# A new order of TensorE's work in the tiles of an encoder attention, one wait less per unit, and a reordered small self attention

### Which function is being tuned?

```python
B, T, Q, D, H, HD = 8, 1444, 100, 128, 16, 8
def _mha(xq, xkv, w_in, b_in, w_out, b_out, bias):
    q, k, v = ...                              # (B, H, T, HD)
    scores = jnp.einsum('bhqd,bhkd->bhqk', q, k) / jnp.sqrt(hd)
    scores = scores + bias[None]
    attn = jax.nn.softmax(scores, axis=-1)
    out = jnp.einsum('bhqk,bhkd->bhqd', attn, v)
    return out.transpose(0, 2, 1, 3).reshape(Bq, Tq, D) @ w_out.T + b_out
x = src                                        # encoder, 1444 tokens per batch
x = x + _mha(_ln(x, ...), _ln(x, ...), ..., eb)
x = x + ffn(_ln(x, ...)); memory = x
y = tgt                                        # decoder, 100 tokens per batch
yn = _ln(y, ...)
y = y + _mha(yn, yn, ..., sb)                  # causal self attention
y = y + _mha(_ln(y, ...), memory, ..., cb)
y = y + ffn(_ln(y, ...))
```

### What does the change do?

In the encoder attention a tile's order becomes: bank, bank, score half, bank, value product of the tile before, score half. The end of a unit has no wait for TensorE's own product any more, and GpSimd's loads wait for `copied` (ScalarE's copy of the unit's result) instead of `unit_done`. In the decoder's self attention the batches are unrolled; the turn of the probabilities goes through two banks in four rounds of four heads; the transposition of a batch's result is issued in the next batch, after its second round, and ScalarE copies it; the value bias is added once when the values are formed; keys and values are read in place, with no copies by GpSimd. The load of the target is issued at the start of the context phase.

```diff
-A_BEHIND = (0, 2)
+A_BEHIND = 1
...
-                wait_alone(pool, unit_done, u + 1, passed["pool"])
+                wait_alone(pool, copied, u + 1, passed["pool"])
...
                     for c in range(NE):
                         if with_b:
                             exponents(u, j, t, c)
-                        if ahead and c in A_BEHIND:
-                            first_pass(va, ja, ta, A_BEHIND.index(c))
+                        if ahead and c == A_BEHIND:
+                            first_pass(va, ja, ta, 0)
                     if with_b:
                         if t > 0:
                             multiply(u, j, t - 1)
                         elif with_last:
-                            finish(u - 1, (j - 1) % SLOTS)
-
-            def finish(u, j):
-
-                multiply(u, j, NT - 1)
-                pe.wait_ge(multiplied, u * NT + NT + 2)
-                pe.sem_inc(unit_done, 1)
+                            multiply(u - 1, (j - 1) % SLOTS, NT - 1)
+                    if ahead:
+                        first_pass(va, ja, ta, 1)
...
+            for i in range(NB):
+                sp.dma_start(m.y[:, i, :], m.inputs["tgt"][:, HW * i:HW * i + HW]).then_inc(m.y_in, 16)
...
-            def step(b, i, ahead):
-                if ahead:
-                    scores(b + 1, 1 - i)
-
-                pe.wait_ge(expd, b + 1 + LEAD)
-                for r in range(2):
-                    pe.wait_ge(turned_out, b * 2 + r + LEAD)
-                    for h in range(8):
-                        last = nc.tensor.transpose(bank[0:Q, 4 + h // 4, Q * (h % 4):Q * (h % 4) + Q], probss[i][:, 8 * r + h, :], m.ident[0:Q, 0:Q])
-                    last.then_inc(turned_mm, 1)
...
+            def turn(b, r):
+
+                n = b * 4 + r
+                if n >= 2:
+                    pe.wait_ge(turned_out, n - 1)
+                for h in range(4):
+                    last = nc.tensor.transpose(bank[0:Q, 4 + r % 2, Q * h:Q * h + Q], probss[b % 2][:, 4 * r + h, :], m.ident[0:Q, 0:Q])
+                last.then_inc(turned_mm, 1)
+
+            def turn_back(b):
+
+                pe.wait_ge(scaled, b + 1)
+                if b:
+                    pe.wait_ge(att_out, b)
+                nc.tensor.transpose(bank[:, 7, 0:Q], out[:, :], m.ident[0:Q, 0:Q]).then_inc(back, 1)
...
+            scores(0)
+            for b in range(B):
+                if b + 1 < B:
+                    scores(b + 1)
+                pe.wait_ge(expd, b + 1)
+                for r in range(4):
+                    turn(b, r)
+                    if b and r == 1:
+                        turn_back(b - 1)
+                average(b)
+            turn_back(B - 1)
...
-                nc.vector.tensor_copy(v[:, 4 * i:4 * i + 4, :].rearrange("p b x -> p (b x)"), bank[0:Q, i, :]).then_inc(v_out, 1)
+                nc.vector.tensor_tensor(v[:, 4 * i:4 * i + 4, :], bank[0:Q, i, :].rearrange("p (b x) -> p b x", b=4), m.row("s_bv")[0:Q, :].unsqueeze(1).to_broadcast([Q, 4, D]), ALU.add).then_inc(v_out, 1)
```

More of the change, by code:

```diff
@@ L544, in attention_phase @@
         multiplied = sem("a_multiplied")
-        unit_done = sem("a_unit_done")
         copied = sem("a_copied")
@@ L649, in store @@
                 i = j % 2
-                wait_alone(sp, copied, u + 2, passed["sp"])
+                wait_alone(sp, copied, u + 1 + SLOTS, passed["sp"])
                 for q in range(NQ):
@@ L741, in _ @@
             pe.sem_inc(multiplied, 2)
-            pe.sem_inc(unit_done, SLOTS)
             pe.wait_ge(constants_in, 16 * (2 * SLOTS + 1))
@@ L777, in multiply @@
                     pe.wait_ge(padded, u + 1)
-                    pe.wait_ge(copied, u + 1)
+                    pe.wait_ge(copied, u + SLOTS)
                 for q in range(NQ):
@@ L823, in _ @@
             unit(NU, NU % SLOTS, with_next=False, with_a=False)
-            finish(NU - 1, (NU - 1) % SLOTS)
+            multiply(NU - 1, (NU - 1) % SLOTS, NT - 1)
         @block.scalar
@@ L828, in _ @@
             act.sem_inc(exp_out, NE)
-            act.sem_inc(copied, 1)
+            act.sem_inc(copied, SLOTS)
             for i in range(2):
@@ L1198, in target_self_phase @@
         x = m.cross
-        qhs, kbs, vbs, probss = ([sb(f"{n}{i}", shape) for i in range(2)] for n, shape in (
-            ("qh", [128, H, Q]), ("kb", [128, Q]), ("vb", [Q, D]), ("probs", [Q, H, Q])))
+        qhs, probss = ([sb(f"{n}{i}", shape) for i in range(2)] for n, shape in (("qh", [128, H, Q]), ("probs", [Q, H, Q])))
         turned = sb("turned", [Q, H, Q])
         top, total = sb("top", [Q, H]), sb("total", [Q, H])
-        out, biased = sb("o", [Q, D]), sb("biased", [Q, D])
+        out = sb("o", [Q, D])
         bank = ctx.enter_context(nc.psum_tensor("s_bank", [128, 8, 512], fp32))
@@ L1206, in target_self_phase @@
         n2 = Norm(nc, ctx, m, "n2", "d_n2s", "d_n2b", like=n1)
[L1207 to L1211, removed]
+        (const_in, masked, q_mm, k_mm, v_mm, q_out, k_out, v_out, gathered, scored, biased_s, topped, shifted, expd, summed,
+         inverted, turned_mm, turned_out, averaged, scaled, back, att_out, proj, y_out, cq_mm, cq_out) = (sem(n) for n in (
+             "const_in", "masked", "q_mm", "k_mm", "v_mm", "q_out", "k_out", "v_out", "gathered", "scored", "biased_s", "topped", "shifted", "expd", "summed",
+             "inverted", "turned_mm", "turned_out", "averaged", "scaled", "back", "att_out", "proj", "y_out", "cq_mm", "cq_out"))
         block = ctx.enter_context(nc.Block())
         mean_ps, var_ps = [bank[:, i, :] for i in (0, 1)], [bank[:, i, :] for i in (2, 3)]
[L1215 to L1221, removed]
         @block.sync
         def _(sp):
-            for i in range(NB):
-                sp.dma_start(m.y[:, i, :], m.inputs["tgt"][:, HW * i:HW * i + HW]).then_inc(y_in, 16)
             sp.dma_start(bias[:, :, :], bass.AP(m.inputs["self_line"].tensor, Q - 1, [[2 * Q - 1, Q], [Q * 2 * Q, H], [1, Q]])).then_inc(const_in, 16)
@@ L1268, in _ @@
         def _(pe):
[L1269 to L1272, removed]
+            pe.wait_ge(m.y_in, 32)
             n1.tensor(pe, m.y, None, mean_ps, var_ps)
@@ L1285, in _, with scores @@
             pe.wait_ge(k_out, 2)
-            def scores(b, i):
-                pe.wait_ge(gathered, b * 3 + 3 + LEAD)
-                pe.wait_ge(biased_s, b * 4 + LEAD)
+            def scores(b):
+                pe.wait_ge(gathered, b + 1)
+                if b:
+                    pe.wait_ge(biased_s, b * 4)
                 for h in range(H):
-                    last = nc.tensor.matmul(bank[0:Q, h // 4, Q * (h % 4):Q * (h % 4) + Q], qhs[i][:, h, :], kbs[i][:, :], start=True, stop=True)
+                    last = nc.tensor.matmul(bank[0:Q, h // 4, Q * (h % 4):Q * (h % 4) + Q], qhs[b % 2][:, h, :], k[:, b, :], start=True, stop=True)
@@ L1293, in scores @@
                     if h % 4 == 3:
                         last.then_inc(scored, 1)
-            def step(b, i, ahead):
-                if ahead:
-                    scores(b + 1, 1 - i)
-                pe.wait_ge(expd, b + 1 + LEAD)
-                for r in range(2):
-                    pe.wait_ge(turned_out, b * 2 + r + LEAD)
-                    for h in range(8):
-                        last = nc.tensor.transpose(bank[0:Q, 4 + h // 4, Q * (h % 4):Q * (h % 4) + Q], probss[i][:, 8 * r + h, :], m.ident[0:Q, 0:Q])
-                    last.then_inc(turned_mm, 1)
-                pe.wait_ge(turned_out, b * 2 + 2 + LEAD)
-                pe.wait_ge(scaled, b + LEAD)
+            def turn(b, r):
[5 more added lines that the diff above has]
+                last.then_inc(turned_mm, 1)
@@ L1308, in step, with average @@
+            def turn_back(b):
+                pe.wait_ge(scaled, b + 1)
+                if b:
+                    pe.wait_ge(att_out, b)
+                nc.tensor.transpose(bank[:, 7, 0:Q], out[:, :], m.ident[0:Q, 0:Q]).then_inc(back, 1)
+            def average(b):
+                pe.wait_ge(turned_out, b * 4 + 4)
+                if b:
+                    pe.wait_ge(scaled, b)
                 for h in range(H):
-                    last = nc.tensor.matmul(bank[0:Q, 6, HD * h:HD * h + HD], turned[:, h, :], vbs[i][:, HD * h:HD * h + HD], start=True, stop=True)
+                    last = nc.tensor.matmul(bank[0:Q, 6, HD * h:HD * h + HD], turned[:, h, :], v[:, b, HD * h:HD * h + HD], start=True, stop=True)
@@ L1318, in _ @@
+            turn_back(B - 1)
+            pe.wait_ge(att_out, B)
             for i in range(NB):
@@ L1326, in _ @@
         def _(pool):
-            for s in (gathered,):
-                pool.sem_inc(s, LEAD)
             n1.gpsimd(pool)
             pool.wait_ge(q_out, 2)
-            pool.wait_ge(k_out, 2)
-            pool.wait_ge(v_out, 2)
             def gather(b):
[L1336 to L1340, removed]
+                if b >= 2:
+                    pool.wait_ge(scored, b * 4 - 4)
```

(70 more changed lines are left out.)

### Where does the old version spend its time?

How to read it: one execution, slowest core, us unless ns; L and a number is a source line. 1 busy time by engine, 2 the same in 40 slices (tenths; PEclk the granted TensorE clock), 3 DMA queues, 4 the chain that set the end, 5 groups by cost and what they waited for, 6 DMA issues and landing times. The chain is left out here.

```text
span 4637.0 us, 186208 instructions
## 1 busy us (share of the span) xinstructions
PE 4242.3 (91%) x70882; PEld 2660.2 (57%) x70882; DVE 3546.0 (76%) x7490; ACT 2892.4 (62%) x5440; POOL 1341.8 (29%) x2280
## 2 busy tenths in 40 slices
PE   5669999999999999999999999999978876799968
PEld 1236666666666666666666666666644435434446
DVE  6669999999999999999999999899842226577422
ACT  2337777777777777777777777777753431144422
POOL 5733232332323323233232332323212214100000
PEclk7779999999999999999999999999989996599978
DMA  5631112111121121111111121111123322111012
GB/s 151 163 85 46 45 43 52 39 46 49 43 52 37 48 49 43 48 39 49 46 46 45 42 49 46 42 48 40 33 86 104 123 72 63 38 28 39 10 43 67
DMA packets 204081, 259.57 MB, mean 56 GB/s; under 512 B 120970, under 2 KB 162362, under 8 KB 203069
## 3 DMA queue, kind: packets, MB, share of 16 engines
q0 software_dynamic: 90816, 144.62, 12.1%
q1 hardware_dynamic: 112502, 103.86, 8.3%
HBM read 183.82 MB, written 61.86 MB: 53 GB/s over the span
## 5 line engine op out<-in xcount | busy, mean ns | idle before, releaser
L699 DVE CUSTOM_DVE_ANT_0 a_ps<-a_ps,strip 121x722 f32<-121x722 f32 (+1 forms) x3072 | 2745.8, 929 | 275.0 <-PE a_ps L751 138.5
L840 ACT ACTIVATE probs<-b_ps 121x482 f32<-121x482 f32 (+3 forms) x4608 | 2350.4, 571 | 728.4 <-PE b_ps L769 392.1
L766 PE MATMUL b_ps<-queries,keys 111*32 111x482 bf16 (+3 forms) x18432 | 1633.6, 368 | 43.4 <-PE o_ps L780 40.9
L751 PE MATMUL a_ps<-keys,queries 108*32 108x361 bf16 (+1 forms) x24576 | 1591.5, 320 | 45.3 <-DMA v_in<-d_v 26.8
L780 PE MATMUL o_ps<-probs,values 121*32 121x361 f32 x12288 | 1253.5, 466 | 0.4 <-ACT probs L840 0.4
L751 PEld LDWEIGHTS a_ps<-keys,queries 108*32 108x32 bf16 (+1 forms) x24576 | 748.1, 97 | 432.5 <-issue 115.7
L766 PEld LDWEIGHTS b_ps<-queries,keys 111*32 111x32 bf16 (+1 forms) x18432 | 631.9, 96 | 486.1 <-ACT probs L840 219.5
L769 PE MATMUL b_ps<-band,ident 96*32 96x284 bf16 (+38 forms) x8704 | 678.4, 247 | 0.0
L586 POOL DMA_DIRECT2D queries<-d_qp x384 | 223.6, 582 | 1208.2 <-PEq L810 1155.0
L780 PEld LDWEIGHTS o_ps<-probs,values 121*32 121x32 f32 x12288 | 464.8, 111 | 42.9 <-ACT probs L840 1.0
L699 DVE DVE_READ_ACCUMULATOR2_ANT tops<- 121x1 f32 (+1 forms) x3072 | 432.9, 141 | 0.0
(11 more groups left out here) (268 smaller groups left out, 3267.5 us busy)
## 6 DMA issues: line engine op xcount, KB each, us to landing
band<-d_band POOLq DMA_DIRECT2D x128, 213.0 KB, 3.1
queries<-d_qp POOLq DMA_DIRECT2D x384, 67.7 KB, 2.6
keys<-d_kp POOLq DMA_DIRECT2D x384, 67.7 KB, 2.8
strip<-in_line POOLq DMA_DIRECT2D x45, 328.0 KB, 3.8
keys<-d_step POOLq DMA_DIRECT2D x128, 101.5 KB, 3.3
d_att<-result SPq DMA_DIRECT2D x512, 11.3 KB
d_vc<-c_vc SPq DMA_DIRECT2D x24, 257.1 KB
x_vals<-d_vc SPq DMA_DIRECT2D x8, 771.4 KB
```

Source lines behind the costliest of these rows:

```text
L699: nc.vector.tensor_tensor_reduce(out=block_ps, in0=block_ps, in1=strip[i][0:rows, x0:x0 + HALF].rearrange("p (c x) -> p c x", c=2), scale= ...
L751: last = nc.tensor.matmul(a_ps[p:p + w, 2 * half + c, 0:KC], queries[j][0:A_ROWS, KT * t + p:KT * t + p + w], keys[j][0:A_ROWS, HALF * hal ...
L766: last = nc.tensor.matmul(b_ps[p:p + w, c, 0:QL[c]], keys[j][0:ROWS, KT * t + p:KT * t + p + w], queries[j][0:ROWS, QS[c]:QS[c] + QL[c]], ...
L840: nc.scalar.activation(probs[0:rows, t % 2, QS[c]:QS[c] + QL[c]], b_ps[0:rows, c, 0:QL[c]], ACT.Exp).then_inc(exp_out, 1)
```

### How long did it take before?

| what | value |
|---|---|
| median of 3 runs | 4641.88 us (4641.53 to 4642.28) |
| profiled execution | 4638.61 us, span 4637.0 us |
| TensorE matmul busy | 4242.3 us (91%) |
| TensorE weight load busy | 2660.2 us (57%) |
| VectorE busy | 3546.0 us (76%) |
| ScalarE busy | 2892.4 us (62%) |
| GpSimd busy | 1341.8 us (29%) |

### What happened to the run time?

New time over old: 0.9823, so faster.

The changed kernel takes 4562.09 us (median of 5 runs, 4553.5 to 4566.35) against 4641.88 us (median of 5, 4639.23 to 4652.47). The ratio is 0.9823 with a 95% interval of 0.9808 to 0.9839: some 80 us less. The profiled executions have spans of 4637.0 and 4554.6 us, 82.4 us apart.

What follows compares the result with a forecast made beforehand. The prediction took TensorE, busy 91% of the span in the encoder attention, as the bound there. Savings of 55 + 5 + 30 + 3 = 93, rounded down to 90 us, gave 4552 us, range 4515 to 4592.

Steps and rivals of the forecast that it cites:

- The wait: Encoder attention, unit's end: dropping TensorE's wait for its own last value product saves 42 to 64 us, taken as 55.
- the new order as a small gain: Encoder attention tile: score halves lie further apart, so VectorE returns each half well before TensorE wants it; 5 us saved.
- the decoder's batches: Decoder self attention: turning back behind the next scores saves 3.4 us a batch, four rounds of turning 1 us; 30 us.
- the earlier load of the target: Load of the decoder's target, issued earlier: perhaps 3 us saved.
- The strongest counter-case: Encoder attention: value product ahead of second score half costs 0.08 us in 1536 tiles, 123 us; near 4675 us; slower 0.05.

### Why the range held, and which steps of the prediction failed

The forecast was 4552 us, from 4515 to 4592; the kernel took 4562.09 us. It was faster, as forecast, by 80 us instead of 90. The sum was 60 us for the encoder attention and 33 for the decoder's self attention, rounded down from 93. Measured in the profiled executions it was 32.6 and 50.3 us. Two errors of opposite sign, 27 us too much and 17 us too little, nearly cancelled, so the close total is luck. The wait is the one large term that was right.

**The main cause.** Of the 82.4 us between the profiled executions 50.3 lie in the decoder's self attention. With that phase put back alone the kernel took 4613.03 us, 50.9 us more than after. The attention's 32.6 us are the difference of two effects that were run apart. Dropping TensorE's wait for its own last product gives 59 us (3107.7 to 3048.4 us in the old order of the tile, 3133.8 to 3075.1 in the new), and the new order of the tile costs 26 to 27 us. With the old order kept and only the wait dropped the whole kernel took 4527.35 us, 35 us less than with both. Between the profiled executions it was 30.1 us, 26.7 of them in the attention.

**Right: the wait.** The prediction read 0.33 us of pure idle and about 0.5 us of lost time at each unit's end, put the gain between 42 and 64 us and took 55; it measured 59, together with the new signal for GpSimd's loads, which was not run apart. The rule behind it is sound: compare the interval across the suspected wait with the same interval in a full tile, and not only the idle that the table of waits names.

**Wrong: the new order as a small gain.** The prediction said that the two score halves would lie further apart (0.85 and 1.1 us instead of 0.7 and 1.25), that VectorE would return each half "well before TensorE wants it again", and gave this 5 us. Over 720 us of both traces the halves start 0.84 and 1.13 us apart before, and 0.85 and 1.13 us after, in the median: only which half has the longer gap changed. Some tiles of the old order do have 0.72 and 1.25 us, but so do some of the new one, the other way round; too few rows were read. And VectorE did not come early. From the end of its work on a half to the first matmul that writes that half again there are 0.24 and 0.29 us in the median after, and there were 0.29 and 0.24 before. Weight loads of score halves waited for its maximum 1673 times between 360 and 3300 us, against 89 before and 198 with the old order and no wait. With the maximum cut from 0.93 to 0.67 us in the new order these waits fell to 33, and the attention took 3048.7 us, where the old order with the full maximum takes 3048.4. So VectorE done earlier gave back as much as the new order had lost. How much of that the old order would gain too is not settled, as the shorter maximum was not run there, and at the loop's end most of the loss stayed.

Where it falls is shown too. A unit of 12 tiles costs 24.06 us with the new order and 23.84 with the old one. At the end of the loop's body, every fourth unit, the new order takes 2.39 us for the tile and the old one 1.94. That is 0.45 us for some 31 turns, 14 us, about half of the loss. The ninth of the twelve tile intervals holds some 10 us more (2.14 us against 2.06). At the loop's end the new order has one score half of 0.3 us between its last wait for VectorE and the branch, and the old order has that and a value product of 0.6 us. With the shorter maximum and the new order the tile at the loop's end still took 2.23 us, 0.29 us more than in the other units, though TensorE hardly waited for VectorE any more. So some 9 of the 14 us come with the place of the branch behind a score half, whatever VectorE does. That a branch needs issued work to hide behind fits both orders, but no trace shows the engine's queue, and the cause stays open. On a branch the page "Runtime: NRT & Kernel Launch" of the Trainium skill, section "Instruction fetch mechanics", says that a taken branch can break the sequential prefetch and stall the fetch. The trace agrees that a turn of the loop can cost, 0.45 us here, but no row shows the fetch itself, and in the old order the turn costs nothing.

**Too small: the decoder's batches.** The prediction took 30 us: 3.4 us a batch for turning back behind the next scores and 1 us for turning in four rounds, at unchanged durations of the matmuls. The eight batches gave 42.1 us. The pauses alone gave 28.8 us of it, close to the forecast in size but not for its reason. Ahead of the turning back TensorE stood 20.8 us in the eight batches before and 0.4 after. With the turning back put right behind the averages, and all else as changed, it stood 4.6 us. So 16.2 of these 20.4 us did not come from putting it off. The trace before shows what TensorE waited for:

```profile
3906.25 2.86 POOL L1338 TENSOR_TENSOR s_qh<-s_q,head_mask 128x1600 f32<-128x1600 f32 x1 [8.32 <-PE s_bank L1309]
3906.60 2.66 DVE L1457 TENSOR_TENSOR s_biased<-s_o,rowv 100x128 f32<-100x128 f32 x1
3909.31 0.43 PE L1313 MATMUL s_bank<-ident,s_biased 100*128 100x100 f32 x1 [3.15 <-DVE s_biased L1457]
...
3976.89 0.29 DVE L1457 TENSOR_TENSOR s_biased<-s_o,rowv 100x128 f32<-100x128 f32 x1
```

VectorE's addition of the value bias took 2.66 us in the six batches in which GpSimd's product for a later batch (2.86 us) ran at the same time, and 0.29 us in the last two, in which GpSimd had no such product. The change adds this bias once, when the values are formed, and GpSimd's product starts at another moment; which of the two counts was not run. The prediction named scaling, bias and turning back as what TensorE waited for, but put the whole gain down to the new place of the turning back.

The other missing term is the granted clock. Its mean over the batches rose from 0.65 to 0.74 of full speed, between the two levels of 1.2 and 2.4 GHz, and the same 648 matmuls were busy 82.57 us instead of 95.89, which is 13.3 us. Undoing one piece shows the link: with turning back put right behind the averages, TensorE's pauses there grew by only 4.2 us, the clock was back at 0.65, and the batches took 18.1 us more, 14.1 of them in slower matmuls. With two rounds of turning instead of four the clock was 0.69 and the batches took 15.5 us more, 7.7 of them in slower matmuls. The page "TensorE: Matmul & The Clock Gate" of the Trainium skill, section "What's actually happening", says that the throttled clock is the default and that activity releases it. The trace agrees: shorter pauses between the same matmuls went with a higher granted clock (0.74 against 0.65). The unrolled batches and the keys and values read in place were not run alone.

**Too small: the phase's start.** The prediction gave 3 us to the earlier load of the target. From the context phase's last matmul to the first scores it was 41.1 us before and 33.5 after, 7.6 us less. The norm's first matmul came 2.9 us earlier, which is the load's share at most. Of the other 4.7 us, 3.1 are TensorE's wait for GpSimd ahead of the first scores, which fell from 7.17 to 4.04 us. GpSimd no longer waits for the keys and values there and no longer copies them, a piece of the change that the prediction did not price. The remaining 1.6 us stay open.

**The strongest counter-case** of the prediction was that the new junctions cost 0.08 us in each of 1536 tiles, 123 us, and make the kernel slower. The right sign with the wrong size: the order costs 0.22 us a unit, 0.018 us a tile in the mean, and it sits in a few tiles, while most tiles are 1.97 to 1.98 us in every version.

### What carries over to other kernels?

When a change has two parts on the same engine, price them as a square of four versions, since a clear gain of one (59 us) hides a loss of the other (27 us). In a stream bound by one engine, try the order that leaves more work between the last wait on another engine and a loop's branch; here it saved 0.45 us a turn. In short serial stretches where TensorE stands often, a pause that is removed pays twice, once as idle time and once as clock: here 42 us, of which only 29 were the pauses. Before a pause is put down to the order of the work, compare the instruction that it waits for with the same instruction elsewhere: here the same addition took 2.66 us or 0.29 us.

### What did the runs show of the hardware beside this?

- The turn of a loop of four units cost TensorE 0.45 us in one order of the tile and nothing in the other (2.39 against 1.94 us for that tile).
- The same addition of 100x128 elements took VectorE 2.66 us beside a GpSimd product of 128x1600 elements and 0.29 us without it.
- VectorE's turn of its own loop, every 16 units, shows as a gap of 1.1 us in VectorE and as one long tile in TensorE. In the kernel after, TensorE's score half waited 1.03 us for the maximum:

```profile
1049.47 0.49 PE L749 MATMUL a_ps<-keys,queries 108*32 108x361 bf16 x8 [1.03 <-DVE tops L698]
```

- The tile with this wait took 3.26 us, and its counterpart took 2.87 us before and 2.96 us with the old order and no wait, where most tiles take 1.97 or 1.98. So the turn of another engine's loop reaches the bounding engine in all three.
- In the kernel after, the 32 average matmuls of a decoder batch took 2.99 us where the granted clock was 1.00 and 5.50 us where it was 0.50.
